# Value products of a head pair in three stretches, narrow score chunks in float32r, and the first expert tiles by weight chunk

## What was changed

The value products of a pair move from eleven places to three. The narrow chunk of the scores of query tiles 4 to 7 becomes three float32r products in place of one float32 product. In the first expert layer, the first four tiles go through the weight chunks one chunk at a time; the low parts of all four weight chunks are made by VectorE in place of two by VectorE and two by GpSimd, and ScalarE makes the first high activations ahead of the first high weights.

```diff
-PV_AT = {1: {4: (0,), 5: (1,), 6: (2,), 7: (3,), 8: (4,), 9: (5,), 10: (6, 7)},
-         0: {12: (0,), 13: (1,), 14: (2,), 15: (3,)}}
+PV_AT = {1: {5: (0, 1, 2, 3), 8: (4, 5, 6, 7)}, 0: {13: (0, 1, 2, 3)}}
...
-Y_ORDER = [("y", 0, t, c) for t in range(NT) for c in range(CHUNKS)] \
+FIRST = 4
+Y_ORDER = [("y", 0, t, c) for c in range(CHUNKS) for t in range(FIRST)] \
+    + [("y", 0, t, c) for t in range(FIRST, NT) for c in range(CHUNKS)] \
...
-            low_activations(0, 0)
-            low_weights(pool, 0, 1, wexp_in)
-            low_weights(pool, 0, 3, wexp_in)
-            low_activations(0, 1)
-            low_activations(0, 2)
-            low_activations(0, 3)
+            for i in range(4):
+                low_activations(0, i)
...
-                    for i in range(2):
-                        split_drain(f, n, 2 * half + i)
+                    split_drain(f, n, 2 * half)
                     if f == 0 and half == 0:
-                        high_weights(1, wexp_in)
+                        high_weights(0, wexp_in)
+                    split_drain(f, n, 2 * half + 1)
+                    if f == 0 and half == 0:
                         root(0, 1)
-                        for c in range(2, CHUNKS):
+                        for c in range(1, CHUNKS):
                             high_weights(c, wexp_in)
...
-            high_weights(0, wexp_in)
             ffn(0, 0)
...
+            def first_ffn():
+
+                for t in range(FIRST):
+                    expert_pair(0, t, 0)
+                weights_turn(0, 0)
+                for t in range(FIRST):
+                    expert_pair(0, t, 1)
+                xnT_turn(0, 1)
+                for t in range(FIRST):
+                    expert_pair(0, t, 2)
+                gate(0, 0, 1)
+                bias(0, 0)
+                for t in range(FIRST):
+                    expert_pair(0, t, 3)
+                bias(0, 1)
+                experts(0, 4)
+                weights_turn(0, 1)
+                experts(0, 5)
+                bias(0, 2)
+                experts(0, 6)
+                bias(0, 3)
+                experts(0, 7)
...
-            ffn(0, 0)
+            first_ffn()
...
-                    if n == BANK:
+                    if n == BANK or qt >= GT:
...
+            low_weights(dve, 0, 1, wexp_in)
+            route(0, 0)
+            for t in range(FIRST):
+                combine_pair(0, t, 0)
             low_weights(dve, 0, 2, wexp_in)
             dve.wait_ge(bhi_ready, 1)
             dve.tensor_tensor(bexp[32:32 + E, :], braw, bexp[0:E, :].bitcast(F32), ALU.subtract).then_inc(blo_ready, 1)
-            route(0, 0)
-            for t in range(3):
-                combine(0, t)
+            for t in range(FIRST):
+                combine_pair(0, t, 1)
+            low_weights(dve, 0, 3, wexp_in)
+            for t in range(FIRST):
+                combine_pair(0, t, 2)
             add_bias(0, 0)
             route(0, 1)
-            combine(0, 3)
+            for t in range(FIRST):
+                combine_pair(0, t, 3)
+            add_bias(0, 1)
             combine(0, 4)
-            add_bias(0, 1)
```

More of the change, by code:

```diff
@@ L800, in gate, with expert_pair @@
                 mm.then_inc(use[1], 1)
+            def expert_pair(f, t, c):
+                use = y_use(("y", f, t, c))
+                bank = begin(use)
+                if t == 0:
+                    pe.wait_ge(whi_ready, CHUNKS * f + c + 1)
+                    pe.wait_ge(wlo_ready[c], f + 1)
+                if t % 2 == 0 and c == 0:
+                    pe.wait_ge(xhi_ready, 4 * f + t // 2 + 1)
+                    pe.wait_ge(xlo_ready, 4 * f + t // 2 + 1)
+                cols = slice(t * P, (t + 1) * P)
+                for k in range(KD):
+                    pe.matmul(bank, xhi[:, k, cols], whi[:, c, k, :], start=(k == 0), stop=False)
+                    pe.matmul(bank, xhi[:, k, cols], wlo[f][:, c, k, :], start=False, stop=False)
+                    mm = pe.matmul(bank, xlo[:, k, cols], whi[:, c, k, :], start=False, stop=(k == KD - 1))
+                mm.then_inc(use[1], 1)
@@ L802, in experts @@
             def experts(f, t):
                 for c in range(CHUNKS):
[L804 to L817, removed]
+                    expert_pair(f, t, c)
+            def first_ffn():
[19 more added lines that the diff above has]
+                experts(0, 7)
@@ L1247, in route, with combine_pair @@
                     .then_inc(wstack_ready, 1)
+            def combine_pair(f, t, c):
+                bank, full, free, prior = y_use(("y", f, t, c))
+                dve.wait_ge(full, prior + 1)
+                for e in range(2):
+                    ins = dve.scalar_tensor_tensor(out=x[:, t, :], in0=bank[:, e * O:(e + 1) * O],
+                                                   scalar=wts[:, t, 2 * c + e:2 * c + e + 1], in1=x[:, t, :],
+                                                   op0=ALU.mult, op1=ALU.add)
+                    if e == 0:
+                        settle(ins)
+                    else:
+                        ins.then_inc(free, 1)
+                        dve.wait_ge(free, prior + 1)
             def combine(f, t):
                 for c in range(CHUNKS):
[L1252 to L1262, removed]
+                    combine_pair(f, t, c)
             def add_bias(f, i):
```

## What the kernel has to compute

```python
def ffn(x):                                   # 8 experts, the best 2 of each token
    top_vals, top_idx = top_k(xf @ gate_w.T, 2)
    w = softmax(top_vals)
    y_all = einsum('td,eod->teo', xf, expert_w) + expert_b
    return sum(take(y_all, top_idx) * w)

def attn(x):                                  # latent queries, keys and values
    c, cp = x @ W_c, x @ W_cp
    q = concat(cp @ W_qc, rope(cp @ W_qr)); k = concat(c @ W_kc, rope(x @ W_kr)); v = c @ W_v
    probs = softmax(causal(q @ k.T / sqrt(192)))
    attn = probs @ v + index_branch(x)
    return attn @ W_o

x = x + 0.5 * ffn(layernorm(x)); x = x + attn(layernorm(x)); x = x + 0.5 * ffn(layernorm(x))
```

## The kernel as it stood

| | before |
|---|---|
| median of three runs | 518.46 us |
| profiled execution, its time | 519.3 us |
| profiled execution, its span | 517.5 us |
| PE busy | 498.5 us, 96% |
| DVE busy | 342.3 us, 66% |
| ACT busy | 252.3 us, 49% |
| POOL busy | 216.2 us, 42% |
| granted TensorE clock, mean | 0.979 |

### Profiler output for the unedited kernel

How to read it: one execution, slowest core, us unless ns; L and a number is a source line. 1 busy time by engine, 2 the same in 40 slices (tenths; PEclk the granted TensorE clock), 3 DMA queues, 4 the chain that set the end, 5 groups by cost and what they waited for, 6 DMA issues and landing times.

```text
span 517.5 us, 7945 instructions
## 1 busy us (share of the span) xinstructions
PE 498.5 (96%) x2620; PEld 343.7 (66%) x2620; DVE 342.3 (66%) x768; ACT 252.3 (49%) x535; POOL 216.2 (42%) x185
## 2 busy tenths in 40 slices
PE   5799999999999999999999999999999989999997
PEld 5688885575665665665665665665665658688885
DVE  4978992625866666676676676676676772329886
ACT  4320116555566566567567567567567453402100
POOL 1520032678338438537537537637636206300100
PEclk9699999988999999999999999999999999999999
DMA  8940020000000000000000000000400000000001
GB/s 283 393 128 0 2 103 1 1 0 1 1 1 1 2 0 0 0 0 0 0 0 0 0 0 0 0 0 0 162 0 1 2 0 1 0 1 0 22 20 42
DMA packets 6157, 15.12 MB, mean 29 GB/s; under 512 B 1392, under 2 KB 3960, under 8 KB 5752
## 3 DMA queue, kind: packets, MB, share of 16 engines
q1 hardware_dynamic: 6136, 14.84, 8.1%
HBM read 13.79 MB, written 1.05 MB: 29 GB/s over the span
## 4 chain that ended last, share of the span: by engine, by line
PE 84%; DVE 5%; ACT 4%; issue 2%; POOL 2%; DMA 1%; SPq 1%; ACTq 0%; DVEq 0%; POOLq 0%
PE TB L1049 14%; PE C L1067 13%; PE S L814 6%; PE S L816 6%; PE S L815 6%; PE S L1034 6%; PE S L1136 5%; PE S L1032 4%; PE S L1030 4%; PE S L1031 4%; PE M L993 2%; PE TB L1057 2%; PE S L885 1%; PE M L997 1%; PE M L994 1%
## 5 line engine op out<-in xcount | busy, mean ns | idle before, releaser
L717 ACT ACTIVATE probs<-S,negmax 128x256 f32<-128x256 f32 (+7 forms) x128 | 95.0, 743 | 74.4 <-DVE negmax L1403 73.8
L1371 DVE COPY pT<-TB 128x512 f32<-128x512 f32 (+3 forms) x135 | 79.8, 591 | 52.6 <-PE TB L1049 51.5
L1049 PEld LDWEIGHTS TB<-ident,probs 128*128 128x128 f32 x576 | 62.8, 141 | 58.0 <-issue 43.2
L1403 DVE TENSOR_REDUCE negmax<-S 128x1 f32<-128x256 f32 (+7 forms) x128 | 96.8, 756 | 6.4 <-PE S L1041 3.1
L1049 PE MATMUL TB<-ident,probs 128*128 128x128 f32 x576 | 95.6, 282 | 5.3 <-DVE pT L1371 1.6
L1067 PE MATMUL C<-pT,values 128*64 128x512 f32 (+3 forms) x384 | 80.0, 507 | 0.1
L1255 DVE SCALAR_TENSOR_TENSOR x<-S,wts,x 128x256 f32<-128x256 f32 x128 | 61.9, 484 | 11.1 <-PE S L816 7.2
L501 POOL TENSOR_TENSOR turned<-qT,cosT 64x512 f32<-64x512 f32 x32 | 41.0, 1281 | 63.8 <-ACT swapped L673 62.6
L1034 PE MATMUL S<-keysT,qT 128*128 128x128 f32 (+2 forms) x192 | 58.9, 389 | 0.8 <-DVE ctxT L1312 0.8
L814 PE MATMUL S<-whi,xhi 128*128 128x512 f32 x128 | 53.1, 415 | 3.2 <-DVE wlo L379 3.2
L1401 DVE TENSOR_TENSOR S<-S,causal 128x128 f32<-128x128 f32 x96 | 28.7, 299 | 36.4 <-PE S L1034 21.8
(11 more groups left out here) (178 smaller groups left out, 788.7 us busy)
## 6 DMA issues: line engine op xcount, KB each, us to landing
wq_room<-in_expert_w SPq DMA_DIRECT2D x8, 512.0 KB, 6.2
pT<-in_W_qc SPq DMA_DIRECT2D x1, 2048.0 KB, 12.4
pT<-in_W_o SPq DMA_DIRECT2D x1, 2048.0 KB, 18.0
x<-in_x SPq DMA_DIRECT2D x4, 256.0 KB, 3.6
wq_room<-in_W_qr SPq DMA_DIRECT2D x1, 1024.0 KB, 8.6
ctxT<-in_W_idx SPq DMA_DIRECT2D x1, 1024.0 KB, 4.8
out<-x SPq DMA_DIRECT2D x3, 256.0 KB, 2.1
pT<-in_W_kc SPq DMA_DIRECT2D x1, 512.0 KB, 13.5
```

The costliest lines, as they stand in the source:

```text
L717: act.activation(probs[:, u % 4, 0:P * (qt + 1)], S[u % 2][:, 0:P * (qt + 1)], ACT.Exp, bias=negmax[:, u % 4:u % 4 + 1], accum_out=sums[:, ...
L1049: mm = pe.transpose(bank[:, k * P:(k + 1) * P], probs[:, v % 4, kt * P:(kt + 1) * P], ident[:, :])
L1371: dve.tensor_copy(dst, src_of(bank)).then_inc(free, 1)
L1403: dve.tensor_reduce(negmax[:, u % 4:u % 4 + 1], S[u % 2][:, 0:P * (qt + 1)], AX.X, ALU.max, negate=True).then_inc(negmax_ready, 1)
```

## A guess before measuring

TensorE was taken to bound the head-pair loop, busy 38.92 of 39.30 us a pair. Savings of 13.5 (stretches), 1 (scores) and 5 (start), less 5 (new waits), gave about 14.5 us less: 504 us, likely 497 to 512.

## On the chip

Change in run time: +0.71%.

The changed kernel took 522.09 us (median of four runs, 521.62 to 522.34) against 518.62 us before. Over all runs, not from the medians, the ratio is 1.0071, with a 95% interval of 1.0051 to 1.0092. The kernel is slower by 3.5 us.

The account below looks back on a forecast made before the run.

Parts of the forecast that it names:

- what a vanished stretch is worth: Value products in the head-pair loop: each stretch that vanishes saves 0.21 to 0.25 us; 59 stretches, 12 to 15 us.
- the narrow score chunks as three float32r products: Scores in the loop: three float32r products come out even at 128 columns, wider ones gain slightly: 0 to 2 us.
- The fear that short float32r products run slower than their columns: Narrow scores in the loop: if short float32r products run slower than their columns, the change loses up to 7 us.
- the start: First expert tiles: most of TensorE's 3.19 us wait for a low weight part and some slow products go: 4 to 6 us.
- the term for new waits: Wide scores in the loop: moved products leave the units after them bare, costing 0.5 to 0.8 us a pair, about 5 us.
- the condition that the prediction itself set: Head-pair loop: a microsecond of TensorE saved counts until the chain of scores, maximum and exponential ends last.
- The strongest way to the other side: Bare units wait 2.5 us a pair more on exponentials, float32r scores cost 7 us, start gains nothing: about 526 us; slower, 0.04.

## Afterwards

### Why the prediction was wrong

The forecast was 504 us, 14.5 us faster; the kernel became 3.5 us slower. The main cause: the value products had filled the time in which TensorE waits for VectorE and ScalarE, and their new places leave it waiting 0.58, 1.12 and 1.55 us in every middle pair, 3.25 us of listed idle time, for about 2.0 us saved by fewer stretches (a stretch is a run of value products between other work). With the old places put back and the rest of the change kept, the kernel took 511.58 us; with the new places alone, 527.52 us. With the same products in four stretches, two of which lie where the 1.12 and 1.55 us arose, it took 502.68 us. (Before: 518.50 us on that chip.)

Right, if a little low: what a vanished stretch is worth, forecast at 0.21 to 0.25 us. A pair without its listed waits is 38.98 - 0.15 = 38.83 us with eleven stretches and 40.23 - 3.40 = 36.83 us with three, which is 0.25 us for each of eight. The kernel with four stretches gives 0.31 us for each of seven (37.43 - 0.75 = 36.68 us). The first figure is on the low side because two of the long waits, listed as 1.12 and 1.55 us, delayed TensorE by 0.15 us more each.

Right, at the upper end: the narrow score chunks as three float32r products, 0 to 2 us. With the old places and the rest of the change, a middle pair is 0.27 us shorter than before (39.25 to 38.98) and the whole loop 1.8 us. The fear that short float32r products run slower than their columns came true only at 128 columns, and there at a small price: three of them take 0.28 us where their columns at the rate of 512 would take 0.17, and the float32 product that they replace took 0.22. Three of 256 take 0.35 us against 0.43, three of 384 take 0.53 us against 0.65.

Right: the start, 4 to 6 us, by removing TensorE's 3.19 us wait for the low part of a weight chunk and some slow products. It gave 5.4 us in the two profiles. Taking the change of the loop in the profiles from the change of the medians leaves 4.2 to 5.1 us in the four kernels that have the new start, and 0.7 us the other way in the one that has the old start and only the new places, where nothing is due. Which of the three changes at the start gave it (tiles by weight chunk, low parts on VectorE, the order of the casts) was not separated.

Wrong: the term for new waits, "0.5 to 0.8 us a pair", which was 3.25 us. It was an allowance, not read off the timeline, and it named one kind of place: the wide scores, which stand in the last of the 16 units of a pair (a unit is one query tile of one head), left bare by the stretch at unit 13. That place costs 0.58 us, at unit 0 of the next pair, as allowed. The other two waits, 2.67 us, are at units 5 and 8, where products of the second group were moved:

- At unit 4 one product had covered the wait for unit 3's exponential, which ScalarE reaches only after three query copies of 0.6 us each. The trace before showed it: that product ran from 277.18 us, and the exponential began at 277.75. In the new kernel the transposes there wait 1.12 us.
- At units 6 and 7 two products had covered a path that the prediction did not list: ScalarE's copy of the turned reciprocals, which empties one of the two banks that the transposes use. The stretch at unit 5 adds to it, since unit 6's scores stand behind 3.65 us of products and ScalarE idles for 4.11 us meanwhile. How the 1.55 us divide between the missing products and the late scores was not separated: the kernel with four stretches changes both.

So the condition that the prediction itself set, that a microsecond of TensorE counts until the chain of scores, maximum and exponential ends last, failed at three places of each pair, and a mean could not show it: VectorE and ScalarE were busy for only 26.6 and 25.2 of 39.3 us. The strongest way to the other side was near in kind (waits of 2.5 us a pair on the exponentials) but slower was given a chance of only 0.04. Its sum is also off: 518.5 less 13.5 for the stretches, plus 20 for the waits of eight pairs and 7 for the scores, is 532 us, not 526, and for the 7 no working was given.

The sum as measured, in the two profiles: a middle pair -0.27 (scores) -2.0 (stretches) +3.25 (waits) = +0.98 us. Six middle pairs are 5.8 us; the last pair, which has two groups of query products in place of four and waits 0.65 and 0.42 us more in that part, lost 2.3 us, the first 0.3 us. With 5.4 us from the start the span goes from 517.5 to 520.5 us.

The Trainium skill's page "TensorE: Matmul & The Clock Gate", section "Step-by-step: what each phase is for", says that matmuls stay in program order and only weight loads are pulled ahead. The trace agrees: TensorE idled for 1.12 us before 276.06 although the value products that it started at 277.08 depended on nothing that happened meanwhile; in the kernel before, the first of them ran in that very gap.

### What to carry to other kernels

Work that waits for nothing is worth most where an in-order engine would otherwise wait; before gathering it, list for each place it leaves what runs on the other engines there and until when, down to copies that only free a bank. An engine at 96% with others at 42 to 66% may owe its 96% to such fill. Gathering pays as far as the gaps stay filled: with the rest of the change the same, four stretches took 502.68 us, three took 522.09 us, eleven took 511.58 us.

### What the runs showed of the hardware

A stretch of 64-row value products costs 0.25 to 0.31 us to enter and leave, beside its columns. The part on the way out, until the next product starts, does not grow with the stretch: one key tile of 512 columns takes 1.01 us, four take 3.59 (277.08 to 280.67 in the new kernel), eight with 3,328 columns take 5.74 (442.54 to 448.28 in the kernel before), which is 0.86 us for each 512 columns and 0.15 us once.

A wait delayed TensorE by more than its idle time in the profile: 1.27 us for 1.12 listed, 1.69 us for 1.55.

Float32r products keep their rate down to 256 columns but not to 128: one of 512 starts 0.23 us after the one before; three on a 384-column chunk take 0.53 us (256.41 to 256.94 in the new kernel) and three on 256 columns 0.35 us (252.15 to 252.50), both in proportion; three on 128 columns take 0.28 us (289.75 to 290.03), where 0.17 would be in proportion.

The start varies from execution to execution. The kernel before and the one with only the new places of the value products have the same start, but reached the loop at 107.44 and 104.59 us. 1.7 us of the difference came with the weights: ScalarE, after waiting for their transfer, began on the first of them at 9.93 us in the one and at 8.25 in the other, and the wait for the same low weight chunk ended at 22.69 and 20.99 us (3.19 and 4.14 us long). About 1.1 us more came with TensorE's clock: between 25 and 30 us the granted clock was 0.66 in the first and 0.95 in the second; of the two levels, the products ran at 1.2 GHz for longer in the first, 0.43 us apart until 27.95 us against 25.31. A gain at the start is therefore better read from medians than from two profiles.
